# A graph network's prelude: order of the transposed x load, the self products and the clearing of counts

### What is the reference?

```python
hr = jnp.einsum('nd,rdo->rno', x, weight)          # 8 relations
msg = hr[edge_type, src]
agg = jax.ops.segment_sum(msg, dst, num_segments=num_entities)
out = jax.nn.relu(agg + x @ self_loop_weight + bias)
x = _layernorm(x + out)
```

### Which lines change?

The load of `xt` is issued ahead of the stores of pieces. TensorE does the self products before it waits for the ranges. ScalarE, not VectorE, adds the bias and writes them to `accT`, ahead of its own wait for the ranges. Of the five remaining strips of `counts` (1600 words a partition each), ScalarE clears two and POOL three, after its last remainder.

```diff
@@ sync
+            sp.dma_start(xt[:, :], xt_in).then_inc(s_w_in, 16)
             for c in range(NC):
                 sp.wait_ge(s_piece, 2 * c + 2)
                 ...
                                  ).then_inc(s_xpout, 16)
-
-            sp.dma_start(xt[:, :], xt_in).then_inc(s_w_in, 16)
@@ gpsimd
                 second_remainder(c)
+            for n in range(3, NC + 1):
+                cells = counts[:, 4 * ZEROS[n]:4 * ZEROS[n + 1]].bitcast(F32)
+                pool.memset(cells, 0.0).then_inc(s_zeroed, 1)
@@ scalar, relation_pass
-                for c in range(NC):
-                    zero_counts(c + 1)
+                for n in range(1, 3):
+                    zero_counts(n)
+                act.wait_ge(s_w_in, 16 * 13)
+                for n, (lo, hi) in enumerate(zip(CUTS, CUTS[1:])):
+                    act.wait_ge(s_prod[0], n + 1)
+                    act.activation(accT[:, lo:hi], self_banks[n % len(self_banks)][:, 0:hi - lo], ACT.Identity,
+                                   bias=b0col[:, 0:1]).then_inc(s_prod_read[0], 1)
                 act.wait_ge(s_ranges, 2)
@@ tensor
                 pe.wait_ge(s_prod_read[0], len(CUTS) - 1)
+                pe.wait_ge(s_ranges, 1)
                 pe.sem_inc(s_picked, 4)
 ...
-            pe.wait_ge(s_ranges, 1)
             relation_pass()
@@ vector, relation_pass
-                for n, (lo, hi) in enumerate(zip(CUTS, CUTS[1:])):
-                    dve.wait_ge(s_prod[0], n + 1)
-                    dve.tensor_scalar(accT[:, lo:hi], self_banks[n % len(self_banks)][:, 0:hi - lo], b0col[:, 0:1], None,
-                                      ALU.add).then_inc(s_prod_read[0], 1)
+                dve.wait_ge(s_prod_read[0], len(CUTS) - 1)
                 dve.wait_ge(s_zeroed, len(ZEROS) - 1)
```

### What did one profiled run look like?

How to read it: one execution, slowest core, us unless ns; L and a number is a source line. 1 busy time by engine, 2 the same in 40 slices (tenths; PEclk the granted TensorE clock), 3 DMA queues, 4 the chain that set the end, 5 groups by cost and what they waited for, 6 DMA issues and landing times.

```text
span 2165.6 us, 54538 instructions
## 1 busy us (share of the span) xinstructions
PE 1828.9 (84%) x14440; PEld 1477.7 (68%) x14441; DVE 1570.5 (73%) x4357; ACT 1099.0 (51%) x2585; POOL 1366.1 (63%) x1395
## 2 busy tenths in 40 slices
PE   3888888888888888886799999999999997599697
PEld 1655565555565656654688888888888886477486
DVE  7676666776676666674599999999999996445356
ACT  6777777777777777772122222222222223555352
POOL 6677777777777777772677777777777772311011
PEclk9999999999999999995799999999999997599798
DMA  7333333333333333331233333333333330000000
GB/s 227 81 87 92 91 91 91 88 90 91 92 91 91 87 90 92 91 83 24 50 66 68 65 68 63 68 63 68 64 68 65 68 64 19 25 7 12 13 12 18
DMA packets 210675, 150.54 MB, mean 70 GB/s; under 512 B 129611, under 2 KB 182080, under 8 KB 210514
## 3 DMA queue, kind: packets, MB, share of 16 engines
q0 software_dynamic: 54144, 96.52, 18.6%
q1 hardware_dynamic: 155954, 52.03, 10.2%
q10 hardware_dynamic: 544, 1.61, 0.2%
HBM read 141.79 MB, written 8.25 MB: 69 GB/s over the span
## 4 chain that ended last, share of the span: by engine, by line
issue 27%; POOL 25%; PE 18%; DVE 13%; ACT 7%; DMA 6%; DVEq 2%; ACTq 1%; POOLq 0%; PEldq 0%; SPq 0%; PEld 0%
POOL early L505 13%; POOL turns L505 12%; PE banks L1074 8%; DMA early<-table_x,idx 5%; DVE late L1556 3%; PE banks L912 3%; ACT turns L634 3%; ACT shared L644 2%; PE banks L1127 1%; DVE shared L1545 1%; PE banks L1022 1%; DVE turns L1556 1%; DVE shared L1341 1%; PE banks L918 1%; PE banks L886 1%
## 5 line engine op out<-in xcount | busy, mean ns | idle before, releaser
L505 POOL DMA_INDIRECT early<-table_x,idx x736 | 718.0, 976 | 240.6 <-issue 207.4
L505 POOL DMA_INDIRECT turns<-table_msg,idx x588 | 572.3, 973 | 184.2 <-issue 180.5
L1022 PE MATMUL banks<-acc,late 125*128 125x240 bf16 x3528 | 389.2, 267 | 29.1 <-DVE turns L1563 29.1
L1022 PEld LDWEIGHTS banks<-acc,late 125*128 125x128 bf16 x3528 | 340.4, 99 | 51.6 <-issue 34.5
L912 PE MATMUL banks<-turns,early 128*128 128x200 bf16 x2352 | 237.5, 251 | 102.8 <-DMA early<-table_x,idx 101.6
L1556 DVE TENSOR_SCALAR late<-srow,nodes 125x512 bf16<-125x512 f16 x882 | 283.3, 388 | 43.3 <-issue 25.8
L1412 DVE TENSOR_SCALAR late<-iota,turns 128x626 bf16<-128x626 f16 x784 | 264.8, 400 | 65.9 <-ACT turns L593 50.2
L1432 DVE TENSOR_TENSOR counts<-counts,banks 125x625 f32 x196 | 158.0, 806 | 211.7 <-PE banks L912 209.7
L593 ACT ACTIVATE idx<-indices 128x4 int32 (+1 forms) x392 | 77.2, 198 | 452.2 <-DVEq L1602 443.6
L912 PEld LDWEIGHTS banks<-turns,early 128*128 128x128 bf16 x2352 | 197.3, 98 | 159.5 <-DMA early<-table_x,idx 151.5
L904 PE MATMUL banks<-late 128*125 128x500 bf16 x784 | 248.9, 396 | 64.1 <-DVE late L1415 30.5
(11 more groups left out here) (173 smaller groups left out, 2836.9 us busy)
## 6 DMA issues: line engine op xcount, KB each, us to landing
turns<-in_ea_t SPq DMA_DIRECT2D x196, 64.0 KB
early<-table_x,idx POOLq DMA_INDIRECT x736
turns<-in_src SPq DMA_DIRECT2D x49, 224.0 KB
shared<-in_src SPq DMA_DIRECT2D x48, 224.0 KB
turns<-table_msg,idx POOLq DMA_INDIRECT x588
table_x<-late SPq DMA_DIRECT2D x5, 420.0 KB
x<-in_x_windows SPq DMA_DIRECT2D x5, 320.0 KB, 7.2
acc<-in_x_t SPq DMA_DIRECT2D x1, 1562.5 KB
```

Of the source, the lines that this page charges most:

```text
L505: pool.indirect_dma_start(rows[:, b, k, 0:TABW[l]] if l > 0 else xrows[:, b, k, :, :].rearrange("p m f -> p (m f)"), None, tables[l].ap(), ...
L1022: last = pe.matmul(picked[t], hot_of(w)[:, t, :], ypieces[:, w, :], start=(w == 0), stop=(w == NW - 1))
```

### How long did it take before?

| quantity | value |
|---|---|
| median of 3 runs | 2170.47 us (2169.68 to 2172.03) |
| the profiled execution: time | 2167.4 us |
| the profiled execution: span | 2165.6 us |
| granted TensorE clock, mean of the span | 0.949 |
| PE / DVE / ACT / POOL busy | 84% / 73% / 51% / 63% |
| gathers of the first pass | 736, 718.0 us busy, 240.6 us idle before them (207.4 of that issue) |
| DMA, first 20 us | busy share 0.81, then 0.97 |

### What was predicted before the run?

Gathers issued by POOL were taken to bind from about 63 us; the reload landing 6.2 us earlier, weighed against possible memset delay of up to 3 us, gave 5 us off: 2165.4 us, range 2161.8 to 2170.3.

### What happened to the run time?

The kernel needs nearly the same time, 0.17% more.

The changed kernel takes 2173.32 us (median of 20 runs, 2171.0 to 2179.25) against 2169.99 us of the kernel before (20 runs): ratio 1.0017, 95% interval 1.0009 to 1.0025. It is 0.17% slower, about 3.3 us; the forecast was 2165.4 us, and 2173.32 lies above its range. The two profiled executions lie further apart than the medians: 2175.19 us, on the slow side of the changed kernel's runs, and 2167.4 us, on the quick side of the other's. So a part of what the two profiles differ by is the draw.

The account below looks back on a forecast made before the run.

Parts of the forecast that it names:

- What the change is worth is how much earlier POOL gets past its start-up waits: First pass: gathers bind, POOL issuing one every 1.25 us, so the gain is POOL's earlier restart, 6.2 us.
- POOL's memsets: Start-up: POOL's three memsets take 4.2 us; if they hold VectorE up, ranges, loads and reload come up to 3 us later.
- The reload of pieces over the transposed x goes out at 34.2 us and lands near 47, and POOL restarts with it, at about 57: Start-up chain: behind SyncE's source loads of 33.21 us, the reload takes 12.5 us and lands 6.2 us earlier, moving POOL's restart.
- The first gather slips by 2.5 us, and it is absorbed, as twenty gathers at 1.25 us end near 54.3: Start-up: transposed x takes DMA ahead of the stores; gathers start at 29.2 us, not 26.73, and end before POOL's new restart.

### Why was the prediction wrong?

The change was forecast to save 5 us, and it cost 3.3. It moved three things: the self products went from VectorE to ScalarE and ahead of the ranges, the clearing of three strips went to GpSimd (POOL), and the load of the transposed x went ahead of the stores. Each is judged alone. "The pass" is the stretch from the 21st to the 736th gather of the first layer, behind the start-up waits; no line of its code was changed.

**"What the change is worth is how much earlier POOL gets past its start-up waits": this step failed, and it is the main one.** The forecast took the pass behind the start as fixed, since POOL issues its gathers back to back there. The start did move: with the self products read by ScalarE, and the other two parts of the change put back, POOL passed its start-up waits at 58.1 us instead of 63.3 to 64.4. But the pass took 921.3 us instead of 914.7 to 917.5, and the kernel ended where it was (ratio 1.0002). **The main cause is the place of VectorE's code.** The change takes seven instructions out of VectorE's program ahead of the pass; all code behind them stands seven instructions earlier, and the untouched pass gets 5.5 us longer: 922.1 us on average of the five profiles so shifted, 916.6 of the six not shifted. Seven one-column memsets put into VectorE's program ahead of the pass, with all else as in the change, brought it from 2173.3 to 2169.1 us (from 1.0017 to 0.9995 of the time before). In the kernel with the other two parts put back, the same seven brought 2170.2 to 2167.4 us. So by the timed runs the place costs 2.8 to 4.3 us.

How the shift acts was read in the traces, not isolated. One interval of VectorE per turn is 0.88 us in all five shifted profiles and 0.80 us in the six others. VectorE's one-hots then begin 0.17 to 0.21 us ahead of a turn's 10th gather instead of 0.27 to 0.28, and that gather takes 0.99 to 1.00 instead of 0.95 us. This one gather's growth is only 2 us over 48 turns, so others share in it. That it is the code's place, and nothing else that seven small instructions do, rests on that first interval, which is within 5 ns of its value in 46 or 47 of 49 turns, long after the seven have run. Why the place makes it longer was not found, and no other number of instructions and no other place for them was tried.

**POOL's memsets: right mechanism, too small a size.** The forecast named the danger that memsets hold VectorE up, gave it up to 3 us and took about 1 us off for it. The cast beside them took 4.37 instead of 0.57 us, and everything behind it came 3.6 us later. Put into the kernel before alone, the clearing by POOL gave 2172.96 us beside 2169.28, ratio 1.0021 (1.0012 to 1.0030). Put back in the changed kernel, it gave 2170.37 us beside 2173.03 for the change, with intervals that overlap. That is about 3 us. The memsets themselves took 4.17 us, the estimate from a larger one had 4.2. The Trainium skill (SBUF — State Buffer, "Who interferes with whom") says that VectorE in a 2-port mode and GpSimd contend for a port pair that they share, that whoever issues first holds it for the whole instruction, and that a cast of VectorE can be in such a mode. The trace agrees, and shows more: the first memset began 0.2 us ahead of the cast, and the cast, 0.57 us long by itself, ended only behind the third.

**The reload of pieces over the transposed x goes out at 34.2 us and lands near 47, and POOL restarts with it, at about 57: failed.** The self products were read by 30.9 us, as forecast (31). The reload went out at 37.7, the fault of the memsets: without them it was 33.8. And it no longer decided. The gathered rows of the second group, asked for at 40.9 us, came at 50.2, and TensorE waited for them; that the reload, now in flight at the same time, made them late is likely and was not isolated. POOL resumed at 63.9 us (61.6 in a second profile). Without the memsets it was 58.7 us. That is near the 57, but by another path and so in part by luck: POOL then waited for nothing ahead of its 21st gather, which followed the 17th.

**The first gather slips by 2.5 us, and it is absorbed, as twenty gathers at 1.25 us end near 54.3: right in effect, wrong in its sum.** It slipped by 4.2 us, to 30.9. With the transposed x loaded first as the only edit it slipped to 31.1 us and the kernel took 2168.1 us, ratio 0.9998 (0.9989 to 1.0006). But the twenty gathers ended at 60.7 us in the changed kernel and not at 54.3. The sum left out POOL's wait ahead of the 17th gather, for ScalarE's indices, which is 3.73 us in the kernel before and 3.74 us in the changed one, where the 17th started at 56.0 us. Four more gathers from there took until 61 us, so POOL could not have restarted at 57, whatever the reload did.

The sum, in microseconds: the start 5.7 earlier (58.1 against the mean of 63.3 and 64.4) by the new reading of self products, about 3 back by the memsets, about 0 by the order of loads, 5.5 back in the pass. That is 2.8 us slower; measured were 3.3. Each term is read from single profiles that vary by 2 to 3 us, so the sum is no proof of any one. What carries the account are the timed kernels: two with the seven filler instructions, one with the memsets as its only edit and one with the order of loads as its only edit. The changed kernel's own two profiles, set against the two of the kernel before, give the same order of size: the 21st gather 1.1 us earlier, the pass 7.4 us longer and the rest 1.2 us shorter. These are 5.1 us and more than the 3.3 of the medians, as both were taken of executions 1.7 to 1.9 us above the changed kernel's median.

### What carries over to other kernels?

In a loop whose engines run close to each other's rhythm, moving instructions out ahead of it can change its time by itself. So read the loop's own length in both traces before crediting a change in the prelude, and try the same change with the count of instructions kept. Work moved to an engine that "idles" is not free if it can hold a neighbour up, as the memsets held up a cast here: look what the neighbour does in that stretch. And a bound engine's late start costs nothing only as long as it has waits of its own still ahead: count all of them, not the largest alone.

### What did the hardware show that was not expected?

- Seven 128x1 memsets more in VectorE's program, 0.75 us of work ahead of the pass, went with a kernel 2.8 to 4.3 us faster (2170.15 to 2167.39 us, 2173.32 to 2169.07).
- A VectorE cast of 128x784 took 4.37 us instead of 0.57 beside three POOL memsets of 4.17 us in all. The memsets were not slowed in turn: a memset of 3150 words took 2.73 us, which makes 4.16 for their 4800.
- A gather's issue on POOL took 0.95 us mostly and about 1.25 us beside certain VectorE steps. The Trainium skill (GPSIMD Engine Reference, "Specifications") says that GpSimd's access to SBUF is shared with VectorE, and that VectorE instructions with two SBUF inputs or in a 2-port mode contend with it. The trace agrees as far as one step goes, and narrows it: the one-hot step of line 1415 of the kernel before has two inputs in SBUF and ran beside all 42 long gathers of the pass, but beside 212 others too, which were not long. It was the start that counted: all 41 gathers that began 0.24 us after the step took 1.24 us or more.
- With the load of the transposed x ahead of the stores, DMA had a hole. The windows of the changed kernel (stretch, length, busy of PE, PEld, DVE, ACT, POOL with counts, clock, DMA share, GB/s):

```profile
0.00:15.00 15.00, 0.00 (x0) 0.01 (x1) 12.30 (x16) 11.07 (x10) 9.56 (x21) 1.00 0.89 296
15.00:18.00 3.00, 0.00 (x0) 0.00 (x0) 2.86 (x5) 1.47 (x3) 2.83 (x4) 1.00 0.30 42
18.00:30.00 12.00, 8.78 (x24) 4.80 (x24) 11.40 (x15) 7.43 (x13) 6.39 (x5) 1.00 0.94 332
```

From 15 to 18 us the share was 0.30, where the kernel before had 0.80, and the issuing of the stores stretched from 10.37 to 15.60 us. That fits a first gather that slips by 4.2 us and not by less. The order of the loads is the cause: the kernel before with this one edit took 15.82 us for the same issuing. What held it up inside was not found.
